# A two-layer graph attention kernel: the second norm half and a turn change slots, and TensorE turns the identity in the opening

## The diff under test

The second half's `ln0_stats` and `ln0_apply` go from slot 30 to slot 29, next to the first half in slot 28. The first `h0_turn` goes from slot 33 to slot 34. At the start of the program TensorE turns the identity matrix 56 times into the two turn banks, before its first fill, and 10 times more right after the two turns of the first graph's features. Nothing reads the results of these turns.

```diff
+WARM_TURNS, WARM_TURNS_BETWEEN = 56, 10
...
-    ("h0_turn", 2, 0, 33), ("h0_turn", 2, 1, 35), ("q0", 2, 0, 38), ("k0", 2, 0, 39), ("n_turn", 0, 1, 40),
+    ("h0_turn", 2, 0, 34), ("h0_turn", 2, 1, 35), ("q0", 2, 0, 38), ("k0", 2, 0, 39), ("n_turn", 0, 1, 40),
...
-    ("ln0_stats", 2, 0, 28), ("ln0_apply", 2, 0, 28), ("ln0_stats", 2, 1, 30), ("ln0_apply", 2, 1, 30),
+    ("ln0_stats", 2, 0, 28), ("ln0_apply", 2, 0, 28), ("ln0_stats", 2, 1, 29), ("ln0_apply", 2, 1, 29),
...
             pe.wait_ge(consts_made, 1)
+
+            for n in range(WARM_TURNS):
+                turn(turn_bank[n % 2][:, 0:P], ident[:, :])
             for k, s, a in plan.walk():
...
                 for key in plan.fills[a]:
                     fill(key)
+                    if key == ("h0_turn", 0, 1):
+                        for n in range(WARM_TURNS_BETWEEN):
+                            turn(turn_bank[n % 2][:, 0:P], ident[:, :])
```

## The computation

```python
h = relu(layernorm(x))
# layer 0: 4 heads of 64, masked softmax
x = x + (softmax(where(adj, q @ k.T * scale, neg)) @ v) @ Wo + bo
h = relu(layernorm(x))
# layer 1: 8 heads of 32; m = h @ map_w.T + map_b, n = m / |m| by head
cos_adj = (n @ n.T * ~adj) > 0.1
p = softmax(where(adj, -1e10, q @ k.T / sqrt(32))) * keep
a = cos_adj * p
x = x + relu((a @ sem) @ gcn_W.T / (a.sum(-1) + 1))
```

## Where the time went without the edit

| | |
|---|---|
| median of 3 runs | 1514.21 us (1509.56 to 1515.66) |
| profiled execution | 1512.8 us, span 1511.0 us |
| TensorE matmul busy | 1453.5 us (96%) |
| VectorE busy | 1079.9 us (71%) |
| ScalarE busy | 1130.8 us (75%) |
| GpSimd busy | 888.0 us (59%) |
| chain that ended last | PE 57%, POOL 13%, issue 10% |

### Profiler output for the unedited kernel

The page is one execution under the profiler, slowest core; times in us unless marked ns, Lnnn a source line. Parts: engine busy times, 40 slices in busy tenths (PEclk is TensorE's granted clock), DMA queues, the critical chain, the costliest instruction groups (busy, mean ns, idle before and its releaser), DMA issues.

```text
span 1511.0 us, 42641 instructions
## 1 busy us (share of the span) xinstructions
PE 1453.5 (96%) x15148; PEld 1134.7 (75%) x15148; DVE 1079.9 (71%) x3417; ACT 1130.8 (75%) x2693; POOL 888.0 (59%) x1188
## 2 busy tenths in 40 slices
PE   6998999999999999999999999999999999998997
PEld 4666777787777777777777877778777777776775
DVE  5555767777677777767777777777767777776797
ACT  3545787877778787787878778787777878777687
POOL 3665756747476583756748476574847748463520
PEclk9999999999999999999999999999999999999999
DMA  4005232243213333232243323334232243313250
GB/s 140 29 2 222 101 127 99 113 154 123 117 57 126 141 127 137 104 126 85 113 154 127 118 70 133 126 118 154 98 127 72 113 154 127 127 59 124 86 228 26
DMA packets 88959, 173.17 MB, mean 115 GB/s; under 512 B 12464, under 2 KB 55984, under 8 KB 88752
## 3 DMA queue, kind: packets, MB, share of 16 engines
q1 hardware_dynamic: 88080, 168.36, 30.0%
q10 hardware_dynamic: 672, 2.10, 0.4%
HBM read 27.81 MB, written 8.39 MB: 24 GB/s over the span
## 4 chain that ended last, share of the span: by engine, by line
PE 57%; POOL 13%; issue 10%; SPq 7%; DVE 5%; ACT 5%; DMA 2%; ACTq 1%; POOLq 0%; DVEq 0%
PE turn L456 13%; PE work L476 12%; PE score L489 6%; PE work L527 6%; PE score L499 6%; PE work L533 5%; SPq L370 4%; PE score L494 4%; POOL parts L921 4%; PE work L611 3%; POOL inv_norm L949 3%; POOL parts L919 2%; PE work L456 2%; ACT prob L788 2%; DVE prob L654 2%
## 5 line engine op out<-in xcount | busy, mean ns | idle before, releaser
L654 DVE CUSTOM_DVE_ANT_0 prob<-score,mask_sb 128x512 f32<-128x512 f32 x768 | 523.0, 683 | 293.9 <-PE score L489 214.2
L797 ACT COPY prob_t<-turn 128x512 f32<-128x512 f32 x768 | 446.7, 583 | 239.7 <-PE turn L456 237.2
L788 ACT ACTIVATE prob<-prob,row_min 128x512 f32<-128x512 f32 x768 | 560.4, 730 | 84.8 <-DVE row_min L654 80.0
L456 PE MATMUL turn<-ident,prob 128*128 128x128 f32 x3072 | 464.3, 274 | 10.5 <-POOL prob L972 8.0
L456 PEld LDWEIGHTS turn<-ident,prob 128*128 128x128 f32 x3072 | 377.7, 141 | 108.5 <-issue 17.4
L666 DVE SCALAR_TENSOR_TENSOR prob<-score,prob 128x512 f32<-128x512 f32 x512 | 350.5, 686 | 6.8 <-ACT prob L788 4.1
L972 POOL TENSOR_SCALAR prob<-prob,sum 128x512 f32<-128x512 f32 x256 | 177.0, 693 | 233.7 <-DVE sum L662 225.3
L494 PE MATMUL score<-stacks 128*128 128x512 f32 x512 | 232.1, 454 | 3.4 <-DVE row_min L654 1.9
L499 PE MATMUL score<-stacks 128*128 128x512 f32 x512 | 227.5, 448 | 2.6 <-DVE row_min L654 1.4
L499 PEld LDWEIGHTS score<-stacks 128*128 128x128 f32 x512 | 96.4, 190 | 102.5 <-issue 85.6
L788 ACT ACTIVATION_READ_ACCUMULATOR prob<-prob,row_min 128x1 f32 x768 | 149.4, 194 | 0.0
(11 more groups left out here) (104 smaller groups left out, 1972.6 us busy)
## 6 DMA issues: line engine op xcount, KB each, us to landing
stacks<-parts SPq DMA_DIRECT2D x378, 256.0 KB, 2.5
stacks<-parts SPq DMA_DIRECT2D x252, 128.0 KB, 2.4
tok<-x_dram SPq DMA_DIRECT2D x16, 512.0 KB, 3.9
adj_raw<-adj_dram SPq DMA_DIRECT2D x32, 256.0 KB, 4.7
x_kept<-x_dram SPq DMA_DIRECT2D x16, 512.0 KB, 4.1
out_dram<-x_kept SPq DMA_DIRECT2D x16, 512.0 KB, 3.2
stacks<-parts ACTq DMA_DIRECT2D x6, 256.0 KB, 3.8
stacks<-parts ACTq DMA_DIRECT2D x4, 128.0 KB, 3.5
```

What stands on the lines that cost most here:

```text
L456: return nc.tensor.transpose(dst, src, ident[:, :])
L654: nc.vector.tensor_tensor_reduce(out=prob[:, r, :], in0=score_bank[plan.score_ring[u.n] % SCORE_BANKS][:, :], in1=(mask0, mask1)[layer][:, ...
L788: nc.scalar.activation(prob[:, r, :], prob[:, r, :], ACT.Exp, bias=row_min[:, r:r + 1], scale=-1.0, accum_out=total).then_inc(exped, 1)
L797: nc.scalar.copy(prob_t[:, u.n % TURN_RING].rearrange("p c q -> p (c q)"), turn_bank[u.n % 2][:, :]).then_inc(turn_copied, 1)
```

## On the chip

Run time stayed within half a per cent, down by 0.24%.

The changed kernel takes 1509.43 us (median of 20 runs, 1505.46 to 1513.09), the kernel before 1512.26 us (median of 20, 1509.56 to 1515.96). The ratio is 0.9976, with a 95% interval of 0.9967 to 0.9985. So the change is faster by 2.8 us by the medians, and by 2.3 to 5.0 us by the interval.

What follows compares the result with a forecast made beforehand. TensorE was taken to bound the kernel, busy 1453.5 of 1511.0 us. Steady part 8 plus opening 2 made 10 us, less 1 to 2 us returning as other waits: 1514.2 becomes 1505.5 us, range 1498 to 1513 us.

Steps and rivals of the forecast that it cites:

- 6.5 to 10 us from the steady part: TensorE's wait for normalised tokens: asking a slot later wins 0.5 to 0.8 us in each of 13 graphs.
- waits that return: Steady part: 1 to 2 us of the gain comes back as other waits, as VectorE and ScalarE catch up while TensorE stands.
- the earlier statistics bring nothing: Steady part: GpSimd is still at the first half, its order unchanged, so earlier second-half statistics gain nothing.
- 2 us in the opening: Start of the program: filling turns put TensorE at its fast rate before the first projections, giving 2 us.
- faster projections: Opening: 11 slow first projection matmuls, 0.40 us apart, run at 0.24 us apart, giving 1.8 us.
- faster feature turns: Opening: the first four turns run at the fast rate, giving about 0.5 us.
- the way to a slower kernel: Slow filling turns delay the first real turn 2 us; bunched GpSimd conversions cost projections 1 us a graph: about 1519 us.
- the likeliest outcome: Whole kernel: faster, chance 0.55, against within 0.5% at 0.41 and slower at 0.04.

## Looking back

### Why the prediction held, and which step of it failed

**Main cause.** Moving the turn of the tokens a slot later removed a wait that a second wait covered. TensorE stood 0.8 us in each of 13 graphs for GpSimd's normalised tokens (10.3 us outside the opening). After the change it stands 0.79 us there for VectorE's row minimum, which frees the score bank: those waits went from 1.9 us in 2 places to 12.1 us in 15. In all 13 graphs the row minimum was ready 0.07 to 0.09 us after the tokens before the change, and 0.04 to 0.05 us after them behind it. With only the slots moved, the kernel took 1512.03 us against 1512.07 us, ratio 0.9999 (0.9986 to 1.0011). What the change gained came with the filling turns: they alone gave 1510.53 us, ratio 0.9984 (0.9972 to 0.9997). The whole change gave 1509.43 us against 1512.26 us, ratio 0.9976 (0.9967 to 0.9985).

**The step that failed: 6.5 to 10 us from the steady part.** The prediction took the 0.8 us a graph as won, because a slot is longer than the wait, and took off 1 to 2 us for waits that return. All of it returned. The timeline of the kernel before named only the wait that TensorE met first; the release it would meet next was on VectorE's rows, with finishing work of 1.4 us just ahead of the row minimum. With VectorE's finishing multiplication cut from 16 heads' blocks to one, the row minimum was ready 0.46 us ahead of the tokens. The kernel before still lost 10.8 us to the tokens, and the changed one lost 5.1 instead of 12.1 us to the row minimum. Both waits were real, side by side.

**Right: the earlier statistics bring nothing.** GpSimd took them up at 1268.32 us where it had been 1268.34; it was busy with the first half.

**Right in kind: 2 us in the opening.** The prediction took 1.8 us from faster projections and 0.5 us from faster feature turns. The projections gained 1.75 us: 24 matmuls in 5.79 instead of 7.54 us. The 0.5 us was mis-sized and not there: its own rows give 0.34 us for four turns (half of 1.94 less 0.63), and in the changed kernel's profile TensorE stood 2.26 us ahead of the eight, which ran at a granted clock of 0.50 in 1.97 us. That was the luck of one execution. Four kernels with the 56 turns were profiled, and two of them had the feature turns fast, eight in 1.09 us. The first scores were 1.28 us earlier on the program's clock, and 1.71 us earlier counted from the first feature turn; with the feature turns fast as well (the changed kernel with less finishing work on VectorE, which is the same in the opening) it was 2.17 us (9.33 against 11.50). The 10 turns between the feature turns and the projections did most of this: with them alone the scores started at 21.85 us, with the 56 alone at 23.16 us, against 23.00 before and 21.72 with both. The Trainium skill, in "TensorE: Matmul & The Clock Gate", section "What's actually happening", says that "the default state is throttled, and activity releases the throttle". These traces agree: the granted clock read 0.50, which is 1.2 GHz, behind gaps of TensorE of 2.04, 2.26 and 2.44 us, and, behind the first two, 1.00 again once TensorE had worked through the feature turns and the 10 filling turns; behind gaps of 1.45 and 1.46 us the work started fast.

**Not met: the way to a slower kernel.** That way had the filling turns hold back the feature turns by 2 us, and the splits of the two turned halves on GpSimd make the projections wait 1 us in every graph. The filling turns ended at 9.67 us, two microseconds ahead of the features, and in the 13 graphs no projection waited for a split of GpSimd. The one wait of a projection for GpSimd's split, 0.5 us at 1407.6 us, is of layer 1, near the end.

**The total.** 1509.43 us lay inside 1498 to 1513 us, but by a gain of 2.8 us where 9 were summed: the range was wide enough for a failed term, and the likeliest outcome, faster by over 0.5%, was not what happened. Luck helped, too: the sum started from 1514.2 us, the median of three runs, where twenty gave 1512.26 us. From there the same sum ends at 1503.6 us, 5.9 us under what was measured.

**What stays open.** The opening explains 1.3 to 1.7 us; the interval asks for 2.3 to 5.0 us in all. In the two profiles the early start had been used up by 148 us: the same copy of ScalarE starts at 148.30 us in both, behind a wait for stack transfers of 2.5 us after the change instead of 0.8, and a granted clock of 0.93 instead of 0.97 in 100 to 150 us. Up to 1370 us the changed kernel was then by turns up to 2.3 us ahead (near 430 us) and up to 1.4 us behind (near 995 us). The difference of 2.9 us arose near the end, in one stretch of each (us, busy time of PE, PEld, DVE, ACT, POOL, granted clock, DMA share, GB/s; before, then after):

```profile
1370.00:1380.00 10.00, 6.81 (x84) 5.27 (x82) 3.40 (x14) 5.69 (x15) 6.89 (x8) 0.72 0.01 2
```

```profile
1370.00:1380.00 10.00, 7.83 (x101) 5.95 (x101) 5.72 (x21) 7.50 (x19) 6.91 (x8) 1.00 0.01 2
```

The matmuls around the stall, before, then after:

```profile
1375.40 1.12 PE L456 MATMUL turn<-ident,prob 128*128 128x128 f32 x4 [3.19 <-POOL prob L972]
...
1380.02 1.72 PE L489 MATMUL score<-k_sb,q_sb 64*128 64x512 f32 x4
```

```profile
1374.65 0.66 PE L457 MATMUL turn<-ident,prob 128*128 128x128 f32 x4 [1.85 <-POOL prob L979]
...
1377.12 1.13 PE L490 MATMUL score<-k_sb,q_sb 64*128 64x512 f32 x4
```

There TensorE waited 3.19 us for GpSimd before and 1.85 us after, and only before did the granted clock fall, to 0.72 on the mean, so that the matmuls behind ran slowly too. The same score matmul started 0.59 us later after the change just ahead of the stall (1372.41 against 1371.82 us), and the next ones 2.90 us earlier behind it (1377.12 against 1380.02). GpSimd had waited for stack transfers, until 1370.79 and 1370.04 us. Eight kernels were profiled, these two and six variants of them. The clock fell at this stall in the four where it lasted 2.86 to 3.19 us (the three kernels without filling turns, and the changed one with less work on VectorE), and not in the four where it lasted 1.85 to 2.71 us (all with filling turns). That fits a change that shortens this stall, but it is one execution of each. Against a large effect of the clock stands its mean over whole executions: 0.9967 in 20 of the changed kernel, 0.9973 in 35 of the kernel before. About 0.001 of the first is the low stretch in the opening, which the profile of the kernel before doesn't record, so what is left, 0.0005 of 1509 us or 0.8 us by estimate, is as large as its own scatter. So whether the change makes such stretches rarer, or the two profiles merely differ by chance, was not settled.

Runs of one kernel spread over 6 to 8 us, and the clock has much to do with that: of the 35 executions of the kernel before, the nine with a mean granted clock of 0.999 or 1.000 took 1508.28 to 1511.31 us, and the nine with 0.996 took 1512.07 to 1515.78 us.

### What to carry to other kernels

Before moving an instruction to hide a wait, look for what the next instructions in that engine's order will wait for, and when that release comes: two releases under 0.1 us apart on different engines mean that removing one wins nothing. The check is on the rows of the other engines, since the list of waits names only the wait met first. Filling work that keeps TensorE at its fast clock has to stand in the gap right ahead of the work it is for: for the projections, 10 turns in a 2 us gap did what 56 turns further ahead did not. And one profile of a kernel is one draw: that of the changed kernel showed the feature turns slow, where two of the four profiles with the 56 turns had them fast.

### What the runs showed that was not expected

- Taking work from VectorE in the changed kernel exposed a third wait behind the second: 7.0 us fewer in waits for the row minimum, and in the one profile, of the slowest of ten executions, 6.5 us more in waits for GpSimd's probabilities. The median fell by 2.7 us.
- The same work taken from the kernel before lowered its time by 3.3 us (1508.73 against 1512.07 us), although the wait of 0.8 us a graph stayed. What that work costs elsewhere was not looked for.
- A stall can cost more than its length: at 1375 us a wait of 3.19 us was followed by turns at half rate (four in 1.12 us where four take 0.66 us in the changed kernel), and 1.34 us more of stall (3.19 against 1.85) came out as 3.49 us at the next score matmuls (0.59 + 2.90).
- The fast clock outlived a gap of 1.45 us: with the 56 turns ending at 10.26 us, eight feature turns from 11.71 us took 1.09 us. With the 56 ending at 9.67 us and a gap of 2.26 us they took 1.97 us. The two other profiles with the 56 turns say the same: 1.09 us behind a gap of 1.46 us, 1.90 us behind one of 2.04 us.
- The granted clock reads 1.00 at the start of a profile until the first change that it records, also where the work is slow. With the 10 turns alone, eight feature turns took 1.94 us, the slow rate, in this stretch:

```profile
12.00:14.00 2.00, 2.00 (x10) 2.00 (x11) 0.90 (x2) 0.00 (x0) 1.76 (x4) 1.00 0.58 115
```

So in an opening the time from one matmul to the next is the better witness: 0.43 us for the first projections of the kernel before, 0.24 us for the later ones.
